# Keys' scratch with all six row blocks, packed by one DMA; expert weights loaded expert by expert

## The diff under test

The scratch gets six blocks instead of three. The keys are written by three DMAs (three, two and one planes), 2,166 KB instead of 1,083 KB, and one DMA over 96 partitions reads them in place of three over 48, 32 and 16 partitions. In step 6 the expert weights load one expert at a time, each after a given unit of the pass, and ahead of the shifts of pass 7 in SyncE's program; before, they were one DMA behind those shifts.

```diff
+HIDDEN_AT = [12 + 3 * e for e in range(E)]
...
-        PACKS = 16 * 2 * PARTS
+        PACKS = 16 * (PARTS + 1)
...
-                    sp.wait_ge(k_out, 16 * (j + 1))
-                    for r, count in PARTS_AT:
-                        src = kscr[nb, 0:count, :, 0:NK].rearrange("t (r g) n -> (t r) g n", g=PAIRS)
-                        sp.dma_start(Kp[r:r + count * 2 * HD, nb, :, :], src).then_inc(pack_in[nb], 16)
+                    sp.wait_ge(k_out, 16 * PARTS * (j + 1))
+                    src = kscr[nb, :, :, 0:NK].rearrange("t (r g) n -> (t r) g n", g=PAIRS)
+                    sp.dma_start(Kp[0:ROWS, nb, :, :], src).then_inc(pack_in[nb], 16)
...
-                    sp.dma_start(kscr[j % 2, :, :, 0:NK].rearrange("t p n -> p t n"), ks[:]).then_inc(k_out, 16)
+                    for r, count in PARTS_AT:
+                        t = r // (2 * HD)
+                        dst = kscr[j % 2, t:t + count, :, 0:NK].rearrange("t p n -> p t n")
+                        sp.dma_start(dst, ks[:, 0:count]).then_inc(k_out, 16)
...
-                        for dst, src in ((env["sgu_raw"], sgu), (env["sdn"], sdn),
-                                         (env["wgu_raw"], wgu.rearrange("e d f -> d e f"))):
-                            sp.dma_start(dst, src).then_inc(raw_in, 16)
+                        sp.dma_start(env["sgu_raw"], sgu).then_inc(raw_in, 16)
+                        sp.dma_start(env["sdn"], sdn).then_inc(raw_in, 16)
+                        for e in range(E):
+                            sp.wait_ge(scored, UNITS * step + HIDDEN_AT[e])
+                            sp.dma_start(env["wgu_raw"][:, e, :], wgu[e]).then_inc(raw_in, 16)
...
                         pack(coming(step))
+                        if step < PASSES - 1:
+                            prefetch(step)
                         shift_rows(coming(step))
...
-                    prefetch(step)
+                    if step == PASSES - 1:
+                        prefetch(step)
...
-                                act.wait_ge(raw_in, 48)
+                                act.wait_ge(raw_in, 16 * (2 + E))
...
-                        dve.wait_ge(k_out, 16 * j)
+                        dve.wait_ge(k_out, 16 * PARTS * j)
...
-        env["scr"] = (nc.dram_tensor("kscr", (2, 3, P, NK_ROW), BF16).ap(), ...
+        env["scr"] = (nc.dram_tensor("kscr", (2, PARTS * (PARTS + 1) // 2, P, NK_ROW), BF16).ap(), ...
```

More of the change, by code:

```diff
@@ L493, in prefetch @@
                         sp.wait_ge(space_free, 1)
-                        for dst, src in ((env["sgu_raw"], sgu), (env["sdn"], sdn),
-                                         (env["wgu_raw"], wgu.rearrange("e d f -> d e f"))):
-                            sp.dma_start(dst, src).then_inc(raw_in, 16)
+                        sp.dma_start(env["sgu_raw"], sgu).then_inc(raw_in, 16)
[3 more added lines that the diff above has]
+                            sp.dma_start(env["wgu_raw"][:, e, :], wgu[e]).then_inc(raw_in, 16)
                     if step == 7:
-                        sp.wait_ge(k_out, 16 * PASSES)
+                        sp.wait_ge(k_out, 16 * PARTS * PASSES)
                         sp.dma_start(env["wdn"], wdn.rearrange("e (a f) c -> f e a c", a=FC)).then_inc(wdn_in, 16)
@@ L1369, in build @@
                 "wdn": key_space[:, 0:E * FC * D].rearrange("p (e a d) -> p e a d", e=E, a=FC)}
-        env["scr"] = (nc.dram_tensor("kscr", (2, 3, P, NK_ROW), BF16).ap(), nc.dram_tensor("qscr", (2, PARTS, 2 * HD, MROWS), BF16).ap(),
+        env["scr"] = (nc.dram_tensor("kscr", (2, PARTS * (PARTS + 1) // 2, P, NK_ROW), BF16).ap(), nc.dram_tensor("qscr", (2, PARTS, 2 * HD, MROWS), BF16).ap(),
                       nc.dram_tensor("mscr", (2, SH, MPAD), BF16).ap())
```

## The program it belongs to

```python
x = x + tanh(g_xattn[0]) * xattn(layernorm(x), ctx, ...)   # x (32, 100, 128), ctx (32, 1444, 96), 16 heads of 8
x = x + tanh(g_ffn[0])   * gated_expert_attention(layernorm(x), ...)   # 16 experts of 64
x = x + tanh(g_xattn[1]) * xattn(layernorm(x), ctx, ...)
x = x + tanh(g_ffn[1])   * moe(layernorm(x), ...)   # 8 experts, top 2, F = 512, and a shared one

def xattn(query, key, ...):
    q, k, v = query @ Wq + bq, key @ Wk + bk, key @ Wv + bv     # in 16 heads
    return softmax(q @ k.T * SCALE) @ v @ Wo + bo
```

## Baseline

| | |
|---|---|
| time, median of 3 runs | 522.94 us (522.11 to 524.72) |
| profiled execution | 521.49 us, span of its slowest core 519.7 us |
| TensorE busy (matmul) | 443.6 us, 85% |
| VectorE busy | 332.4 us, 64% |
| ScalarE busy | 303.3 us, 58% |
| GpSimd busy | 155.3 us, 30% |
| DMA | 43.15 MB, 40.9% of 16 engines' span on the main queue |
| HBM read, written | 32.04 MB, 10.08 MB |

### Its profile

The page is one execution under the profiler, slowest core; times in us unless marked ns, Lnnn a source line. Parts: engine busy times, 40 slices in busy tenths (PEclk is TensorE's granted clock), DMA queues, the critical chain, the costliest instruction groups (busy, mean ns, idle before and its releaser), DMA issues. The chain is left out here.

```text
span 519.7 us, 13808 instructions; the slowest of 8 cores (511.0 to 519.7 us)
## 1 busy us (share of the span) xinstructions
PE 443.6 (85%) x5222; PEld 326.9 (63%) x5222; DVE 332.4 (64%) x980; ACT 303.3 (58%) x692; POOL 155.3 (30%) x151
## 2 busy tenths in 40 slices
PE   1795688998899899989898989999979696699996
PEld 0352466766686666767676767677656454577874
DVE  3888576767854887377738683778744303695663
ACT  0352465885765686458646765678758485463331
POOL 1635461233322523070506050422000040143510
PEclk9996587997999998999899989999989878599999
DMA  9848674177049104750276007900782940000000
GB/s 185 252 111 156 109 127 80 34 141 118 3 110 160 22 3 84 119 90 3 51 136 105 3 7 155 131 2 26 146 123 69 317 122 1 1 1 1 1 0 18
DMA packets 19008, 43.15 MB, mean 83 GB/s; under 512 B 4823, under 2 KB 5879, under 8 KB 18815
## 3 DMA queue, kind: packets, MB, share of 16 engines
q1 hardware_dynamic: 18943, 42.27, 40.9%
HBM read 32.04 MB, written 10.08 MB: 81 GB/s over the span
## 5 line engine op out<-in xcount | busy, mean ns | idle before, releaser
L645 ACT ACTIVATE probs<-scores 128x400 f32<-128x400 f32 (+1 forms) x384 | 177.4, 507 | 83.0 <-PE scores L1060 81.8
L980 PE MATMUL slot<-k_r,Qm 128*128 128x480 f32 (+1 forms) x312 | 142.5, 495 | 13.6 <-DVE mx L744 3.8
L1060 PE MATMUL scores<-Qp,Kp 99*128 99x200 bf16 (+1 forms) x768 | 125.9, 263 | 9.1 <-ACT probs L645 5.2
L740 DVE TENSOR_REDUCE mx<-slot 128x1 f32<-128x484 f32 x104 | 68.4, 658 | 74.6 <-PE slot L980 74.3
L1060 PEld LDWEIGHTS scores<-Qp,Kp 99*128 99x128 bf16 (+1 forms) x768 | 61.0, 106 | 56.8 <-issue 26.5
L1074 PE MATMUL o_ps<-probs,V 128*9 128x100 f32 (+1 forms) x3072 | 91.1, 264 | 0.0
L980 PEld LDWEIGHTS slot<-k_r,Qm 128*128 128x128 f32 x312 | 62.5, 208 | 25.8 <-DVE mx L744 9.6
L1074 PEld LDWEIGHTS o_ps<-probs,V 128*9 128x9 f32 (+1 forms) x3072 | 66.0, 95 | 20.0 <-ACT probs L645 8.4
L625 ACT ACTIVATE over<-slot 128x480 f32<-128x480 f32 x104 | 60.1, 578 | 19.0 <-PE slot L980 18.5
L744 DVE CUSTOM_DVE_ANT_0 over<-slot,over 128x480 f32<-128x480 f32 x104 | 67.8, 651 | 4.7 <-PE slot L980 4.2
L517 POOL TENSOR_TENSOR key_space<-key_space 128x480 f32<-128x480 f32 (+1 forms) x24 | 27.3, 1138 | 111.3 <-DVE key_space L728 111.3
(11 more groups left out here) (236 smaller groups left out, 604.4 us busy)
## 6 DMA issues: line engine op xcount, KB each, us to landing
kscr<-key_space SPq DMA_DIRECT2D x8, 1083.0 KB, 8.2
Kp<-kscr SPq DMA_DIRECT2D x8, 1083.0 KB
Kp<-kscr SPq DMA_DIRECT2D x8, 722.0 KB
expert_space<-in_f_wgu SPq DMA_DIRECT2D x1, 4096.0 KB, 17.2
Kp<-kscr SPq DMA_DIRECT2D x8, 361.0 KB
ctx<-in_ctxT SPq DMA_DIRECT2D x4, 541.5 KB, 15.0
expert_space<-in_f_w SPq DMA_DIRECT2D x1, 2048.0 KB, 19.7
Qp<-qscr SPq DMA_DIRECT2D x8, 150.0 KB
```

The source lines that it names most:

```text
L645: nc.scalar.activation(probs[0:w, n % NP_], scores[0:w, n % NE, 0:QW], ACT.Exp).then_inc(exped, 1)
L740: now_read(nc.vector.tensor_reduce(mx[:, 0, i:i + 1], src[:, 0:CUT[1]], AX.X, ALU.max), step, kind, n)
L980: last = nc.tensor.matmul(slot[:, 0:CUT[part + 1] - CUT[part]], rounded(Qm[:, j % 2, cols(i // NTH, P)]), rounded(k_r[:, j % 2, CUT[part]: ...
L1060: last = nc.tensor.matmul(scores[0:KW[n], unit % NE, cols(a, 2 * NQ)], Kp[0:ROWS + SH, nb, g, KS[n]:KS[n] + KW[n]], Qp[0:ROWS + SH, nb, co ...
```

## Forecast, written ahead of the run

The prediction took TensorE as busy 85% of the span, with passes of about 46 to 55 us, mostly compute. Its terms summed as 522.9 + 9 - 4 - 3 = about 525 us, range 517 to 531.

## Measured

The changed kernel takes 536.44 us (535.87 to 539.42, 4 runs) against 522.53 us (520.35 to 524.72, 4 runs): the medians stand 13.9 us apart. The profiled execution took 536.16 us; the span of its slowest core is 534.3 us.

A forecast was written before the change was run, and what follows sets the result against it.

The forecast's parts named there:

- the doubled write: VectorE's three waits in the first batches' passes: about 5.5 us more per write, partly passed on, 9 us more in all.
- the single pack: First pack at the start: one DMA over 96 partitions saves about 5 us, counted as 4 us; no later pass gains.
- the expert loads: Loading expert weights in pass 6 takes away ScalarE's 3.0 us wait, counted as 3 us back.
- the likeliest case of the forecast: Whole kernel slower by over 0.5%, chance 0.40; within 0.5% had 0.32, faster by over 0.5% had 0.28.
- half to three quarters: Share of the 5.5 us longer write charged at each of VectorE's three waits, 9 us more together.
- The counter-case: Three key writes overlap well, costing only 2 us more each; pack and weights give full 7 us: about 518 us.

## Review

### Why the prediction was wrong

The forecast was 525 us, range 517 to 531, as a sum of three terms: 9 us for the doubled write, 4 us back from the single pack, 3 us back from the expert loads. The kernel took 536.44 us, against 522.53 us before. Slower was the likeliest case of the forecast, and that was right; the size was not.

- **The main cause.** The doubled key write makes VectorE wait until the key planes may be overwritten, three times in the first passes: 30.4 us of waiting instead of 6.9 us, and TensorE waits for VectorE in turn. With the planes of the first three batches in buffers of their own, and everything else of the change left in, the kernel took 521.1 us where the kernel before took 520.7 us on the same chip. That shows the wait, and not the extra 8.9 MB of HBM traffic, as the cause of the 14 us. Some smaller cost beside it stays open: the expert loads gave 3.9 us by themselves, and the kernel with these buffers has them and shows no gain.
- **The failed step: how much of the longer write passes on.** The write's own growth was nearly right: 5.5 us more were estimated, and 6.2 to 6.8 us were measured. The prediction then charged only half to three quarters of it in each of the three places where VectorE waits, 9 us in all, and no row of the trace gave that share. Nearly all of it passed on: VectorE's three releases came 6.8, 12.4 and 16.5 us later than before, which is 6.8, 5.6 and 4.1 us more each time. In these passes the keys form a chain. The first late landing delays VectorE, that delays GpSimd's split, and that the second write (issued at 65.46 instead of 59.20 us). The third write stands in SyncE's program behind the shifts of pass 1, and these are late with the pass (108.12 instead of 98.48 us). With the doubled write alone the kernel was 19.4 us slower, so the term was half its size.
- **The single pack: size nearly right, place only in part.** 4 us were forecast, all at the start. With six blocks and three packs the kernel was 19.4 us slower than before, with six blocks and one pack 13.6 us, so the single pack gave about 5.8 us (4.7 us if the two times, from two chips, are compared straight). That no later pass gains was not borne out: in pass 6 TensorE idled 4.4 us with the three packs and 1.2 us with the one, on the slowest core of each.
- **The expert loads: right alone, nothing in company.** 3 us were forecast, and alone they gave 3.9 us (516.8 against 520.7 us). On top of the scratch no gain is seen: the ratio to the kernel before is 1.0303 (1.0256 to 1.035) for the whole change and 1.0254 (1.0184 to 1.0325) for the scratch alone. The traces suggest why. With the longer write the last pack is issued later, and with it the loads; they crowd together, and the shifts of pass 7, which SyncE issues behind them, take 10.0 us instead of the 4.6 us with the loads alone, so that TensorE idles 4.53 us. With the key planes in buffers of their own the shifts still took 8.5 us, and no gain came back. No run moved the loads or the shifts to try it. The prediction added the terms as if they were independent.
- **The counter-case**, about 518 us, rested on the three writes overlapping so well that each round cost only 2 us more. They did saturate the DMA engines, at 189 GB/s where the single write stood at 0.68 of their time and 136 GB/s, but twice the bytes at 1.4 times the rate still lasted 6 us longer.

With the terms as measured the sum is 522.5 + 19.4 - 5.8 + 0 = 536.1 us, next to the measured 536.4 us. This is no test of the terms one by one, as the 5.8 us are a difference of two of these kernels and the 0 is read from the whole change.

### What to carry to other kernels

When a transfer holds a buffer that the next round must overwrite, look for the chain from release to release before taking a share off a longer transfer: where the wait already ends last, it was here passed on nearly in full, from round to round. The length of a wait in a profile is not its price: the kernel before lost nothing by 6.9 us of it (520.97 us without these waits, 520.70 us with them), and the changed kernel about 14 us by 30.4 us, and only moving the data to other buffers told which. Here two more buffers for the first rounds took away the loss from the doubled bytes.

### What the runs showed of the hardware

- **Three packs over few partitions each were slower than one over 96.** The same 2,166 KB of the first pack went at 135 to 165 GB/s through DMAs over 48, 32 and 16 partitions, and at 225 to 226 GB/s through one over 96, with a DMA share near 1 both times. The number of DMAs and their partitions changed together here. The Trainium skill, "SBUF — State Buffer", section "Door 1: The DMA port swizzle", says that partitions 32 apart share a port and partitions 64 apart do not, so that partitions 0 to 63 reach half of the ports. The trace agrees in direction: the first of the three packs fills partitions 0 to 47. No run moved the same pieces to other partitions, so the ports as the cause remain argued.
- **A small transfer waits for the bulk ahead of it.** The write of the 9.8 KB of shifts came through in 1.4 us when the DMA engines were nearly free (share 0.07), and took 4.6 us behind spread expert loads and 10.0 us behind crowded ones.
- **TensorE idles in pass 6 while a pack loads the DMA engines**, on nothing that the profile shows: 3.0 us on the slowest core of the kernel before (1.8 to 3.4 us over its eight cores), 4.4 us with the doubled write and three packs (3.2 to 4.4 us), 1.2 us with one pack (at most 1.2 us). What it waits for was not tried.
